# Scores and context of an attention layer by groups of 8 tokens, each matmul in one quadrant of the TensorE array

**Profiler page.** One profiled execution on the slowest core, in us unless ns is written; L12 is line 12 of the kernel. 1 busy time (PEld: TensorE's weight loads), 2 busy tenths in 40 slices (PEclk: granted clock), 3 DMA queues, 4 the chain that ended last, 5 costly groups with the idle time before them and its releaser, 6 DMA issues. The chain is left out here.

```text
span 3082.0 us, 37530 instructions
## 1 busy us (share of the span) xinstructions
PE 2900.6 (94%) x13822; PEld 2271.0 (74%) x13822; DVE 1735.0 (56%) x2438; ACT 814.6 (26%) x1114; POOL 426.9 (14%) x452
## 2 busy tenths in 40 slices
PE   7999999999998999999568999999997999999995
PEld 6777776666665778888457888888875888888884
DVE  6877766666767767777543444344444444444434
ACT  2333333333334322222032222212133212222211
POOL 0222221111111222222230000000006000000003
PEclk9999999999999999999769999999998999999998
DMA  6565577445346776675142111111114211111112
GB/s 211 194 220 200 192 241 228 138 140 179 129 152 183 184 167 145 144 163 118 40 162 71 48 54 41 54 41 54 47 58 170 108 48 48 48 48 48 47 41 75
DMA packets 236760, 360.61 MB, mean 117 GB/s; under 512 B 53024, under 2 KB 119200, under 8 KB 236640
## 3 DMA queue, kind: packets, MB, share of 16 engines
q1 hardware_dynamic: 221920, 316.00, 34.8%
q0 software_dynamic: 9536, 33.58, 3.0%
q10 hardware_dynamic: 5184, 9.44, 1.1%
HBM read 257.84 MB, written 101.11 MB: 116 GB/s over the span
## 5 line engine op out<-in xcount | busy, mean ns | idle before, releaser
L1422 DVE TENSOR_TENSOR f_acc<-f_o_ps,f_acc 128x512 f32<-128x512 f32 x512 | 346.4, 689 | 243.2 <-PE f_o_ps L1644 243.1
L1626 PE MATMUL f_h_ps<-f_xt_hi,f_w_hi 128*128 128x512 f32 x1024 | 401.9, 392 | 13.6 <-DVE f_xt_lo L1429 13.6
L1644 PE MATMUL f_o_ps<-f_w_hi,f_h_hi 128*128 128x512 f32 x1024 | 401.0, 392 | 14.3 <-DVE f_acc L1422 14.3
L1644 PE MATMUL f_o_ps<-f_w_lo,f_h_hi 128*128 128x512 f32 x1024 | 400.5, 391 | 0.0
L1626 PE MATMUL f_h_ps<-f_xt_lo,f_w_hi 128*128 128x512 f32 x1024 | 400.5, 391 | 0.0
L1644 PE MATMUL f_o_ps<-f_w_hi,f_h_lo 128*128 128x512 f32 x1024 | 400.3, 391 | 0.0
L1626 PE MATMUL f_h_ps<-f_xt_hi,f_w_lo 128*128 128x512 f32 x1024 | 400.3, 391 | 0.0
L577 DVE SCALAR_TENSOR_TENSOR p_stacked<-p_mm,p_bias,p_cs 64x512 f32<-64x512 f32 x384 | 288.0, 750 | 187.0 <-ACT p_squares L730 150.6
L1516 ACT ACTIVATE f_w_hi<-f_raw 128x1024 fp32r<-128x1024 f32 x128 | 135.1, 1055 | 921.1 <-DMA f_raw<-in_w 921.0
L1410 DVE TENSOR_TENSOR f_w_lo<-f_raw,f_w_hi 128x1024 fp32r<-128x1024 f32 x128 | 156.4, 1222 | 341.6 <-ACT f_w_hi L1516 341.6
L489 POOL TENSOR_TENSOR p_stage<-p_stage,p_spread 128x512 f32<-128x512 f32 x128 | 170.6, 1339 | 561.6 <-DMA p_spread<-norm_scratch 552.2
(11 more groups left out here) (177 smaller groups left out, 4587.8 us busy)
## 6 DMA issues: line engine op xcount, KB each, us to landing
f_raw<-in_w SPq DMA_DIRECT2D x128, 512.0 KB, 3.6
p_spread<-norm_scratch SPq DMA_DIRECT2D x256, 128.0 KB, 3.8
feat_scratch<-p_stage SPq DMA_DIRECT2D x128, 256.0 KB, 2.9
p_xt<-in_x SPq DMA_DIRECT2D x32, 512.0 KB, 4.2
h_scratch<-p_h_hi SPq DMA_DIRECT2D x64, 256.0 KB, 4.4
h_scratch<-p_h_lo SPq DMA_DIRECT2D x64, 256.0 KB, 4.7
p_h_hi<-h_scratch SPq DMA_DIRECT2D x64, 256.0 KB, 3.7
p_h_lo<-h_scratch SPq DMA_DIRECT2D x64, 256.0 KB, 4.5
```

The costliest lines, as they stand in the source:

```text
L1422: nc.vector.tensor_tensor(acc[at], o_ps[j % O_BANKS][:], acc[at], ALU.add).then_inc(added, 1)
L1626: last = nc.tensor.matmul(h_ps[b][f][:], a, w, start=(k == 0 and t == 0), stop=(k == KT - 1 and t == 2))
L1644: last = nc.tensor.matmul(o_ps[j % O_BANKS][:], a, b, start=(f == 0 and t == 0), stop=(f == FT - 1 and t == 2))
```

**Old kernel.**

- time, median of 3 runs: 3080.24 us (3076.78 to 3080.9)
- the profiled execution's own time: 3083.82 us
- span of its profile: 3082.0 us, 37530 instructions
- granted TensorE clock over the span: 0.97 of full speed
- PE busy: 2900.6 us (94%)
- VectorE busy: 1735.0 us (56%)
- ScalarE busy: 814.6 us (26%)
- GpSimd busy: 426.9 us (14%)
- scores matmuls, first to last start: 982.6 to 1476.3 us

**Computes.**

```python
kp, qp = features(k), features(q)                  # per token and head: 64 values
k, v = repeat(k, 2), repeat(v, 2)                  # 8 key heads serve 16 query heads
kv  = einsum('bhsf,bhsd->bsfd', kp, v)             # per token: 64 x 64, summed over the heads
out = einsum('bhsf,bsfd->bhsd', qp, kv)            # per token and query head: 64 values
x = x + layernorm(out.reshape(b, s, 1024) @ Wo.T + bo)
```

**Change tried.** A group is now 8 tokens: the stationary operand is 8 heads x 8 tokens (64 columns), the moving operand 8 query heads x 8 tokens (64 columns), and the result 64x64. The even groups write partitions 0 to 63 of the score banks and the odd ones partitions 64 to 127; the two halves of the query heads sit in the two halves of the rows, as before, and write two banks. So a scores matmul uses one of four quadrants of the array. In the context the rows are the 64 of a group, the columns the two token parities, and each half of the rows has a bank of its own. A tile takes 32 scores matmuls and 32 context matmuls of 64 columns, where it took 16 and 16 of 128 columns. Per tile the mask is two VectorE operations of 128x512, where it was four, and a step is a whole tile. The V rows of a block of 512 tokens come by 16 DMAs, where there were 8, and the key features are laid out by 8 tokens.

```diff
-    SUPER = 4 * GROUP
-    SPT = P // SUPER
+    SUB = GROUP // 2
+    SUBS = GROUP // SUB
+    PER_TILE = P // GROUP
...
-                for g in range(KV_HEADS):
-                    sp.dma_start(vg[b][g * GROUP:(g + 1) * GROUP, :, :], v_rows[bk, g]).then_inc(block_in[b], 16)
+                for c in range(SUBS):
+                    for g in range(KV_HEADS):
+                        first = c * HEAD + g * SUB
+                        sp.dma_start(vg[b][first:first + SUB, :, :], v_rows[bk, c, g]).then_inc(block_in[b], 16)
...
-            def mask(s):
-                dve.wait_ge(att_done, s + 1)
-                if s >= 2:
-                    dve.wait_ge(ctx_done, s - 1)
+            def mask(t):
+                dve.wait_ge(att_done, t + 1)
+                if t >= 2:
+                    dve.wait_ge(ctx_done, t - 1)
                 for r in range(2):
-                    src = att_ps[s % 2][r][:].rearrange("p (gh t a) -> p gh t a", t=PAIRS, a=2)
-                    dst = att[s % 2][:, :, :, :, r::2].rearrange("p a t g h -> p (g h) t a")
-                    mine = own[:].rearrange("p (t a) -> p t a", a=2).unsqueeze(1).to_broadcast([P, 4 * Q_TILES, PAIRS, 2])
+                    src = att_ps[t % 2][r][:].rearrange("p (nh t a) -> p nh t a", t=PAIRS, a=2)
+                    dst = att[t % 2][:, :, :, :, r::2].rearrange("p a t n h -> p (n h) t a")
+                    mine = own[:].rearrange("p (t a) -> p t a", a=2).unsqueeze(1).to_broadcast([P, PER_TILE * Q_TILES, PAIRS, 2])
                     last = nc.vector.tensor_tensor(dst, src, mine, ALU.mult)
...
-                for g in range(4):
-                    tok = slice(first + g * GROUP, first + (g + 1) * GROUP)
-                    for r in range(2):
-                        half = slice(r * HEAD, (r + 1) * HEAD)
-                        last = nc.tensor.matmul(att_ps[s % 2][r][:, g * P:(g + 1) * P], kf[s // SPT % 2][half, s % SPT * 4 + g, :, :],
-                                                qf[bk % 2][half, :, tok], start=True, stop=True)
+                for n in range(PER_TILE):
+                    for c in range(SUBS):
+                        m = SUBS * n + c
+                        tok = slice(first + m * SUB, first + (m + 1) * SUB)
+                        for r in range(2):
+                            half = slice(r * HEAD, (r + 1) * HEAD)
+                            last = nc.tensor.matmul(att_ps[t % 2][r][c * HEAD:(c + 1) * HEAD, n * HEAD:(n + 1) * HEAD],
+                                                    kf[t % 2][half, m, :, :], qf[bk % 2][half, :, tok], start=True, stop=True)
...
-                for g in range(4):
-                    for a in range(2):
-                        last = nc.tensor.matmul(ctx_ps[s % 2][a * HEAD:(a + 1) * HEAD, g * P:(g + 1) * P],
-                                                vg[bk % 2][:, first + g, :], att[s % 2][:, a, :, g, :], start=True, stop=True)
+                for n in range(PER_TILE):
+                    for c in range(SUBS):
+                        rows = slice(c * HEAD, (c + 1) * HEAD)
+                        for a in range(2):
+                            last = nc.tensor.matmul(ctx_ps[c][a * HEAD:(a + 1) * HEAD, n * HEAD:(n + 1) * HEAD],
+                                                    vg[bk % 2][rows, first + n, :], att[t % 2][rows, a, :, n, :], start=True, stop=True)
```

More of the change, by code:

```diff
@@ L60, in attention_phase @@
     tiles = tokens // P
-    SUPER = 4 * GROUP
-    SPT = P // SUPER
+    SUB = GROUP // 2
+    SUBS = GROUP // SUB
+    PER_TILE = P // GROUP
     GROUPS = TOK_BLOCK // GROUP
     HALVES = width // 512
-    PAIRS = GROUP // 2
+    PAIRS = SUB // 2
     feature_scale = 2.0 / HEAD
     XR = 4
-    BLOCK_DMAS = 1 + KV_HEADS
-    assert SPT == HALVES == 2
+    BLOCK_DMAS = 1 + SUBS * KV_HEADS
+    assert SUBS == HALVES == 2 and SUB * KV_HEADS == HEAD
     with ExitStack() as ctx:
@@ L85, in attention_phase @@
         var_eps, neg_half, rstd = small[:, 0:1], small[:, 1:2], [small[:, 2 + b:3 + b] for b in range(2)]
-        own = kept("m_own", [P, GROUP])
+        own = kept("m_own", [P, SUB])
         br = kept("m_br", [P, 1])
@@ L127, in attention_phase @@
         qf[1] = sb("qf1", [P, Q_TILES, TOK_BLOCK])
-        kf[1] = sb("kf1", [P, P // GROUP, KV_HEADS, GROUP])
-        att = [sb(f"att{b}", [P, 2, PAIRS, 4, HEADS]) for b in range(2)]
+        kf[1] = sb("kf1", [P, P // SUB, KV_HEADS, SUB])
+        att = [sb(f"att{b}", [P, 2, PAIRS, PER_TILE, HEADS]) for b in range(2)]
         bo = sb("bo", [P, width])
         kraw = [sb(f"kraw{b}", [P, KV_HEADS, P]) for b in range(2)]
-        kf[0] = sb("kf0", [P, P // GROUP, KV_HEADS, GROUP])
+        kf[0] = sb("kf0", [P, P // SUB, KV_HEADS, SUB])
         ctx_hi, ctx_lo = [None] * 2, [None] * 2
@@ L202, in attention_phase @@
         score_stored = sem("m_score_stored")
-        v_rows = v_scratch.rearrange("(b n t) (g d) -> b g t n d", n=GROUPS, t=GROUP, d=HEAD)
+        v_rows = v_scratch.rearrange("(b n c t) (g d) -> b c g t n d", n=GROUPS, c=SUBS, t=SUB, d=HEAD)
         feats = feat_scratch.rearrange("b u p n -> b p u n")
@@ L365, in load_block @@
                 if bk >= 2:
-                    sp.wait_ge(ctx_done, SPT * TILES * (bk - 1))
+                    sp.wait_ge(ctx_done, TILES * (bk - 1))
                 sp.dma_start(qf[b][:], feats[bk, :, KV_HEADS:KV_HEADS + Q_TILES, :]).then_inc(block_in[b], 16)
-                for g in range(KV_HEADS):
-                    sp.dma_start(vg[b][g * GROUP:(g + 1) * GROUP, :, :], v_rows[bk, g]).then_inc(block_in[b], 16)
+                for c in range(SUBS):
+                    for g in range(KV_HEADS):
+                        first = c * HEAD + g * SUB
+                        sp.dma_start(vg[b][first:first + SUB, :, :], v_rows[bk, c, g]).then_inc(block_in[b], 16)
             def load_k(t):
@@ L613, in slot, with context_low @@
                     low(split_at(g))
-            def mask(s):
-                dve.wait_ge(att_done, s + 1)
-                if s >= 2:
-                    dve.wait_ge(ctx_done, s - 1)
+            def mask(t):
+                dve.wait_ge(att_done, t + 1)
+                if t >= 2:
+                    dve.wait_ge(ctx_done, t - 1)
                 for r in range(2):
-                    src = att_ps[s % 2][r][:].rearrange("p (gh t a) -> p gh t a", t=PAIRS, a=2)
-                    dst = att[s % 2][:, :, :, :, r::2].rearrange("p a t g h -> p (g h) t a")
-                    mine = own[:].rearrange("p (t a) -> p t a", a=2).unsqueeze(1).to_broadcast([P, 4 * Q_TILES, PAIRS, 2])
+                    src = att_ps[t % 2][r][:].rearrange("p (nh t a) -> p nh t a", t=PAIRS, a=2)
+                    dst = att[t % 2][:, :, :, :, r::2].rearrange("p a t n h -> p (n h) t a")
+                    mine = own[:].rearrange("p (t a) -> p t a", a=2).unsqueeze(1).to_broadcast([P, PER_TILE * Q_TILES, PAIRS, 2])
                     last = nc.vector.tensor_tensor(dst, src, mine, ALU.mult)
                 last.then_inc(masked, 1)
[L626 to L631, removed]
+            def context_low(t, c):
+                rows = slice(c * HEAD, (c + 1) * HEAD)
+                dve.wait_ge(ctx_hi_done, SUBS * t + c + 1)
+                nc.vector.scalar_tensor_tensor(out=ctx_lo[t % 2][:, rows, :], in0=ctx_ps[c][:].rearrange("p (n x) -> p x n", n=PER_TILE),
+                                               scalar=feature_scale, in1=ctx_hi[t % 2][:, rows, :].bitcast(F32),
                                                op0=ALU.mult, op1=ALU.subtract).then_inc(ctx_lo_done, 1)
@@ L678, in _ @@
                 if t < tiles:
-                    for s in (SPT * t, SPT * t + 1):
-                        mask(s)
+                    mask(t)
                 if t == 0:
@@ L685, in _ @@
                 if t < tiles:
-                    for s in (SPT * t, SPT * t + 1):
-                        context_low(s)
+                    for c in range(SUBS):
+                        context_low(t, c)
                 if t >= 2:
@@ L767, in normalise, with context_high @@
                 nc.scalar.activation(y[t % 2][:], y[t % 2][:], ACT.Identity, bias=y_shift, scale=y_rstd).then_inc(y_normed, 1)
-            def context_high(s):
-                t = s // SPT
-                act.wait_ge(ctx_done, s + 1)
+            def context_high(t, c):
+                act.wait_ge(ctx_done, t + 1)
                 if t >= 2:
                     act.wait_ge(y_done, HALVES * (t - 1))
-                nc.scalar.activation(ctx_hi[t % 2][:, :, 4 * (s % SPT):4 * (s % SPT) + 4],
-                                     ctx_ps[s % 2][:].rearrange("p (g c) -> p c g", g=4), ACT.Copy,
-                                     scale=feature_scale).then_inc(ctx_hi_done, 1)
+                nc.scalar.activation(ctx_hi[t % 2][:, c * HEAD:(c + 1) * HEAD, :], ctx_ps[c][:].rearrange("p (n x) -> p x n", n=PER_TILE),
+                                     ACT.Copy, scale=feature_scale).then_inc(ctx_hi_done, 1)
             def lay_out(t):
```

(57 more changed lines are left out.)

**Effect.** Run time went down by 1.0%.

The changed kernel takes 3047.02 us (median; 3043.72 to 3052.51 in 4 runs), the kernel before beside it 3080.57 us: a ratio of 0.9895, 95% interval 0.9877 to 0.9912. That is 33.5 us less. The profiled execution took 3043.72 us and is 40.1 us shorter in its span than the one before.

What follows compares the result with a forecast made beforehand. It took TensorE as the attention loop's limit: 0.7 to 0.9 us less per tile and kind, times 2 kinds and 32 tiles, gives 45 to 58 us off about 3080. Expected 3031 us, range 3020 to 3068; chance of faster 0.82.

Steps and rivals of the forecast that it cites:

- TensorE sets the pace of the loop, so its savings count in full: Attention loop: matmuls busy without a gap for 62.5 us of four tiles, VectorE 44.05 us, so scores and context savings count fully.
- A set of four in 0.055 to 0.07 us, 45 to 58 us in all: Scores and context: 16 sets of four make 0.9 to 1.1 us per tile and kind, 0.7 to 0.9 less.
- The halved mask only adds slack: VectorE masks fall from 3.88 us per tile to about 2, without gain, as context starts 2.2 us after masks end.
- Only two quadrants stream at once, or a pair costs its 0.11 us whatever its length: Scores and context, two rivals: 1.8 us again, near 3080 us (same 0.10); or 3.6 us each, about 3190 us (slower 0.08).
- Waits should not take it back; eight more DMAs per block have some 60 us of cover: Attention loop: VectorE gets shorter too, the projection's 5.6 us lies between context and its use, and the added DMAs are covered.

**Why the prediction was right, and where it fell short.**

The main cause of the gain is that four matmuls of 64x64 quadrants stream through the array at once, where two halves did before. Scores and context of a tile fell from 2.06 and 1.97 us to 1.16 each, and a tile from 15.47 to 13.77 us. With the same small matmuls, small masks and DMAs, but in an order in which neighbours use only two quadrants, a tile took 15.26 us and the kernel 3091 us, no faster than before. The Trainium skill says in TensorEngine Tiling (Array Packing), under Tiling Modes, that there are four tiles of 64x64 and that different tiles can load weights and run matmuls in parallel. The traces agree: a new set of matmul records starts every 0.058 us whether it holds four or two, so that 46 records start in 0.7 us with four quadrants and 24 with two.

Point by point:

- *TensorE sets the pace of the loop, so its savings count in full.* Right in 26 of the 31 gaps from scores to scores, which hold nothing but TensorE's work and last 13.77 us each; VectorE fell from 70% busy to 65%.
- *A set of four in 0.055 to 0.07 us, 45 to 58 us in all.* Right for the loop by itself: 0.058 us, 1.7 us per tile, 53 us.
- *The halved mask only adds slack.* Right: with masks of half the size but two quadrants at a time a tile was only 0.2 us shorter than before.
- *Only two quadrants stream at once, or a pair costs its 0.11 us whatever its length.* Neither happened. With two quadrants at a time a pair of 64 columns costs 0.058 us, about half of the 0.11 us of 128 columns.
- *Waits should not take it back; eight more DMAs per block have some 60 us of cover.* This is the step that failed. The number of V loads indeed did not matter: with the mask tensor's old room, 8 loads instead of 16 left the time the same (3037.5 against 3038.5 us). But the x rows that a residual (the sum of x and the layer's output) needs are issued behind those loads, which hold the queue of SyncE for 14.6 us in the kernel before and 17.5 in the changed one. In one early place the residual therefore began only 23.3 and 24.6 us after the block's first load was issued, while TensorE came sooner: it lost 2.5 us there in the kernel before and 9.5 in the changed one. From the first scores to the context of tile 6 (counted from 0) it took 112.0 us before and 109.0 after, so 3 us were left of six tiles' gain. With the x rows issued first the place was gone, and with the mask's room and the 8 V loads of before the kernel took 3028.1 us, against 3037.5 with the x rows behind. The prediction looked at the cover of the loads themselves and not at what waits behind them.
- *Left out altogether: the addresses.* The smaller mask tensor moved the operands of the projections by 32 bytes, and TensorE's rate there fell by 1.1% (1334 records in 340 us instead of 1349). With the tensor's old room alone the rate was back at 1349 records and the kernel took 3038.5 us, 8.5 less.

The sum for the profiled pair: 53 us in the loop, less 7.0 for the larger hole at the x rows (9.5 - 2.5), less 2.5 in the first four tiles, which saved 4.3 us and not 6.8. The loop began 4.1 us later, at 986.65 instead of 982.6 us: the slower records ahead of it cost 7.9 us, and a shorter stop of TensorE between the two sweeps of the projections (3.1 us instead of 6.8) gave back the rest. What lies behind the loop was 0.8 us shorter. That makes 40.2, where the spans differ by 40.1. The medians differ by 33.5, as the profiled execution after was the fastest of its four runs and the one before slower than all four runs beside it. The stop and the periods of the first tiles differ from profile to profile (tile 1 took 15.6 us in one and 21.1 in another with nothing changed but the order of later loads); what makes them vary is not settled. With both causes removed, and V by 8 loads, the kernel gained 51.8 us, near the middle of the 45 to 58 us predicted for the loop, so no third loss of size is left.

The forecast of 3031 us was 16 us too low, mainly for these two losses. That the time still lies between 3020 and 3068 us is owed to a range that was wide on that side: no term of the sum allowed for either loss.

**What to carry to other kernels.**

When a matmul has 64 rows and 64 columns to spare, cut it to quadrants and order the instructions so that neighbours use different ones: the order alone was worth about 42 us here (8.6 us over the kernel before in one order, 33.5 under it in the other). Before counting a faster engine's gain in full, look along the queue for loads that are only just in time, for they do not come sooner with it and eat the gain; put the next needed small load ahead of the big one. And when a change resizes a small tensor, look at what its neighbours' addresses do: compare a stage that the change leaves alone, by records per stretch.

**What the runs showed of the hardware that was not expected.**

- SBUF addresses matter to TensorE. With the moving operand of the fp32r projections moved by 32 bytes (its first tile from byte 84928 to 84896) records started 0.2333 us apart instead of 0.2291 at the same granted clock of 1.00: 1334, 1333 and 1333 in 340 us in the three profiles with the moved tiles, against 1348 or 1349 in the five others. A moved stationary operand changed nothing (0.233 us in all eight). Which addresses are good ones the runs do not say: the matmuls that stream the weights, which did not move, take the slower 0.233 us everywhere.
- A set of four quadrant matmul records costs what a set of two costs: one set every 0.058 us, with 64 columns each. Four at once are twice as fast as two, apart from the first set of a group, which the next follows only after 0.107 us.
- Twice the count of V DMAs at the same bytes lengthens their issue much less than twice: one block's 8 loads held the queue for 15.48 us with the tokens in another order and 16 loads for 17.50; the two kernels' own loads of that block took 14.59 and 17.45 us.
